# An attention block and a routed feed-forward: the opening, the store of x1, the last chunks and one macro's routing are rearranged

### What does this kernel compute?

```python
x = L0_attn_x                                   # (1, 4096, 256), f32
# attention block, groups of 64 tokens, HID 512, QK 128
normed = layernorm(layernorm(x)) * g + b        # outer norm, then the block's own
hid = silu(normed @ W_h + b_h); v, gate = hid[..., :512], hid[..., 512:]
qk = silu(normed @ W_qk + b_qk)                 # four scaled copies: quad_q, lin_q, quad_k, lin_k
attn = relu(quad_q @ quad_k.T / 64 + rel_bias) ** 2
out = attn @ v + lin_q @ (sum over all tokens of lin_k.T @ v / 4096)
x = x + (gate * out) @ W_out + b_out + layernorm(x)
# feed-forward, 8 experts, two chosen for each token and each of three matrices
xt = layernorm(x)
g = moe(xt, router_gate, w_gate)                # 256 -> 1024
u = moe(xt, router_up, w_up)                    # 256 -> 1024
x = x + moe(silu(g) * u, router_down, w_down)   # 1024 -> 256
```

### Which lines change?

In the opening the first 8 tiles of x are loaded and their statistics taken in two halves of 4 tiles; the other three chunks of x are loaded after the small constants have landed; ScalarE's first norm waits for its two vectors alone, and VectorE makes the bias table and the next chunk's statistics later within the first macro. The store of x1 (4 MB) is cut into four, placed by count of products between the loads of four `w_up` slabs. The last read-back goes in 8 chunks of 2 tiles per half instead of 4 of 4. The sixth macro's (M - 3) norm, turned rows and logits move from ahead of GATE_A's table to behind it, among the gate's first tiles, as those of the last two macros already are; all one-hot batches stand together, and the last macro's input copy gets a buffer of its own (`xn_last`). GATE_B, UP_A and UP_B are routed two tiles later, and the second half of the early gate rows three tiles later.

```diff
 GATE_A, GATE_B, UP_A, UP_B, DOWN_A, DOWN_B = ROUTINGS
-CHUNKS = 4
+CHUNKS = 8
+CHUNK = HT // CHUNKS
+
+LATE = {M - 3: 1, M - 2: 3, M - 1: 5}
...
 EARLY_H = {51 + 3 * n: n for n in range(HELD_H)}
-EARLY_H.update({113 + 3 * n: HELD_H + n for n in range(HELD_H)})
+EARLY_H.update({116 + 3 * n: HELD_H + n for n in range(HELD_H)})
...
-ROUTED_FROM = {GATE_B: 6, UP_A: 18, UP_B: 30, DOWN_A: max(INNER_A) + 1}
+ROUTED_FROM = {GATE_B: 8, UP_A: 20, UP_B: 32, DOWN_A: max(INNER_A) + 1}
 INNER_DOWN = {2 + t: HT + t for t in range(HT)}
...
         y_s.append(cut(INNER))
+        xn_last = y_s[2].rearrange("p (s d) -> p s d", s=SUB)
...
-        FIRST_CONSTS, CONSTS, LATER_CONSTS = 4, 6, 5
+        NORM_CONSTS, FIRST_CONSTS, CONSTS, LATER_CONSTS = 2, 2, 6, 5
...
-            load_x(0)
+            sp.dma_start(x_sb[:, 0:SUB, :], x_v[:, 0:SUB, :]).then_inc(first_x.sem, 16)
+            sp.dma_start(x_sb[:, SUB:8, :], x_v[:, SUB:8, :]).then_inc(chunk_loaded[0].sem, 16)
             sp.dma_start(buckets, bucket_in).then_inc(buckets_loaded.sem, 16)
+            sp.wait_ge(consts_loaded.sem, 16 * CONSTS)
             for c in range(1, 4):
...
+            words = T * D // HELD
             for e in range(HELD):
+                sp.wait_ge(y_mm.sem, 2 + 8 * e)
                 load_slab(SPARE_SLAB + e, e, w_up)
...
                 landed += 1
-            sp.dma_start(x1_d[:, :], x_flat).then_inc(x1_stored.sem, 16)
+                sp.wait_ge(y_mm.sem, 6 + 8 * e)
+                sp.dma_start(x1_d[:, e * words:(e + 1) * words], x_flat[:, e * words:(e + 1) * words])\
+                    .then_inc(x1_stored.sem, 16)
             sp.wait_ge(y_mm.sem, AT[UP, 0])
...
             pool.wait_ge(later_loaded.sem, 16 * LATER_CONSTS)
-            with pool.Fori(0, M // 2) as it:
+            def add_bias(xn, added):
+                alone(pool)
+                pool.tensor_tensor(xn, xn, bo_row.unsqueeze(1).to_broadcast([P, SUB, D]), ALU.add)\
+                    .then_inc(added.sem, 1)
+
+            for b in range(2):
+                pool.wait_ge(xn_ready.sem, xn_ready.after(b))
+                add_bias(xn_s[b], xb_ready)
+            pool.wait_ge(xl_ready.sem, xl_ready.after(0))
+            add_bias(xn_last, xb_last)
+            with pool.Fori(1, M // 2 - 1) as it:
                 for b in range(2):
                     pool.wait_ge(xn_ready.sem, xn_ready.after(it * 2 + b))
-                    alone(pool)
-                    pool.tensor_tensor(xn_s[b], xn_s[b], bo_row.unsqueeze(1).to_broadcast([P, SUB, D]), ALU.add)\
-                        .then_inc(xb_ready.sem, 1)
+                    add_bias(xn_s[b], xb_ready)
+            pool.wait_ge(xn_ready.sem, xn_ready.after(M - 2))
+            add_bias(xn_s[0], xb_ready)
...
-            load(g_col[:, :], ln_g, first_loaded)
-            load(b_col[:, :], ln_b, first_loaded)
+            load(g_col[:, :], ln_g, norm_loaded)
+            load(b_col[:, :], ln_b, norm_loaded)
             load(wqk_sb, w_qk.rearrange("(k p) n -> p k n", p=P), first_loaded)
...
             act.activation(silu_first[:, :], zeros[:, 0:1], ACT.Silu)
-            act.wait_ge(first_loaded.sem, 16 * FIRST_CONSTS)
-            act.wait_ge(consts_loaded.sem, 16 * CONSTS)
+            act.wait_ge(norm_loaded.sem, 16 * NORM_CONSTS)
+
             def two_macros(it):
...
                     act.wait_ge(link_ready.sem, link_ready.room(m))
+                    act.wait_ge(consts_loaded.sem, 16 * CONSTS)
                     act.activation(qk_t, bank[2][:, :], ACT.Silu, bias=bqk_col[:, :]).then_inc(qkt_ready.sem, 1)
...
             act.wait_ge(shift_made.sem, shift_made.after(0))
-            xn_out(0, 0)
-            xn_out(1, 1)
-            with act.Fori(0, M // 2 - 1) as it:
+            xn_out(0, xn_s[0], xn_ready)
+            xn_out(1, xn_s[1], xn_ready)
+            xn_out(M - 1, xn_last, xl_ready)
+            with act.Fori(0, M // 2 - 2) as it:
                 for b in range(2):
...
                     x2_root(m)
-                    xn_out(m + 2, b)
+                    xn_out(m + 2, xn_s[b], xn_ready)
                     x2_out(m)
                     x2_turned(m, (6, 7))
+            x2_root(M - 4)
+            xn_out(M - 2, xn_s[0], xn_ready)
+            x2_out(M - 4)
+            x2_turned(M - 4, (6, 7))
...
-            x2_root(M - 2)
             turned(0)
+            x2_root(M - 3)
             for g in range(ALL):
...
                 if g == 0:
-                    x2_out(M - 2)
-                    x2_root(M - 1)
+                    x2_out(M - 3)
+                    x2_root(M - 2)
                 if g in INNER_A:
...
                 if g == 1:
+                    x2_turned(M - 3, (1, 3))
+                    x2_out(M - 2)
+                    x2_root(M - 1)
+                if g == 3:
                     x2_turned(M - 2, (1, 3))
                     x2_out(M - 1)
-                if g == 3:
+                if g == 5:
                     x2_turned(M - 1, (1, 3))
...
             project(M - 2)
-            turn_x2(M - 3, 6, 7)
             mix(M - 1, 1, M // 2 - 1)
-            logits(M - 3, 6)
...
                 beside(g, g, INNER_A, 1)
-                if g == 1:
-                    turn_x2(M - 2, 1, 3)
-                if g == 2:
-                    logits(M - 2, 1)
-                if g == 3:
-                    turn_x2(M - 1, 1, 3)
-                if g == 4:
-                    logits(M - 1, 1)
+                for m in LATE:
+                    if g == LATE[m]:
+                        turn_x2(m, 1, 3)
+                    if g == LATE[m] + 1:
+                        logits(m, 1)
                 for k, first in ROUTED_FROM.items():
...
                 alone(dve)
-                dve.tensor_copy(mean[:, ds(c * n, n)], mv[:, :, 0])
-                dve.tensor_scalar(root_in[:, 0:n], mv[:, :, 1], EPS, None, ALU.add)
-                dve.tensor_scalar(root_in[:, n:2 * n], mv[:, :, 1], 1.0 + EPS, EPS * EPS, ALU.mult, ALU.add)\
+                dve.tensor_copy(mean[:, ds(c * n, n)], mv[:, 0:n, 0])
+                dve.tensor_scalar(root_in[:, 0:n], mv[:, 0:n, 1], EPS, None, ALU.add)
+                dve.tensor_scalar(root_in[:, n:2 * n], mv[:, 0:n, 1], 1.0 + EPS, EPS * EPS, ALU.mult, ALU.add)\
                     .then_inc(dve_step.sem, 1)
                 dve.wait_ge(dve_step.sem, step.next())
-                inverse_roots()
+                inverse_roots(2 * n)
                 dve.tensor_copy(rstd[:, ds(c * n, n)], inv[:, 0:n])
...
+            dve.wait_ge(first_x.sem, 16)
+            chunk_stats(0, SUB)
+            centred(xh, 0, rstd12).then_inc(xh_ready.sem, 1)
             dve.wait_ge(chunk_loaded[0].sem, chunk_loaded[0].landed(0))
-            chunk_stats(0)
-            centred(xh, 0, rstd12).then_inc(xh_ready.sem, 1)
+            chunk_stats(1, SUB)
...
                                   ALU.add).then_inc(quad_ready.sem, 1)
-                if bias is not None:
-                    bias()
-                if next_chunk is not None:
+                if next_chunk is not None and bias is None:
                     chunk_stats(next_chunk)
...
                 dve.tensor_copy(link_n.rearrange("p s q -> p (s q)"), bank[7][:, :]).then_inc(linkn_ready.sem, 1)
+                if bias is not None:
+                    bias()
                 dve.wait_ge(sim_mm.sem, sim_mm.after(m))
...
                 dve.tensor_tensor(lin_kv, lin_kv, bank[7][:, :], ALU.add).then_inc(kv_used.sem, 1)
-
-            for c in range(1, 4):
+                if bias is not None:
+                    dve.wait_ge(chunk_loaded[1].sem, chunk_loaded[1].landed(0))
+                    chunk_stats(next_chunk)
+
+            first_pass(0, False, 1, bias_table)
+            for c in range(2, 4):
                 dve.wait_ge(chunk_loaded[c].sem, chunk_loaded[c].landed(0))
-            first_pass(0, False, 1, bias_table)
             first_pass(1, False)
...
-            def projected_half(m, b, h):
-                if h == 0:
-                    dve.wait_ge(xb_ready.sem, xb_ready.after(m))
+            def projected_half(m, xn, h, ready=None, count=0):
+                if ready is not None:
+                    dve.wait_ge(ready.sem, count)
                 dve.wait_ge(proj_mm.sem, proj_mm.after(m * 2 + h))
...
                                   bank[4 + h][:, :].rearrange("p (s d) -> p s d", s=2),
-                                  xn_s[b][:, 2 * h:2 * h + 2, :], ALU.add).then_inc(proj_used.sem, 1)
+                                  xn[:, 2 * h:2 * h + 2, :], ALU.add).then_inc(proj_used.sem, 1)
             def projected(m, b):
-                for h in range(2):
-                    projected_half(m, b, h)
+                projected_half(m, xn_s[b], 0, xb_ready, xb_ready.after(m))
+                projected_half(m, xn_s[b], 1)
...
             take_ranks(GATE_A, 7, 0)
-            normalise(M - 3)
-            projected_half(M - 2, 0, 0)
```

(72 more changed lines are left out.)

### What does the profiler show before the change?

One profiled execution on the slowest core, in us unless ns is written; L12 is line 12 of the kernel. 1 busy time (PEld: TensorE's weight loads), 2 busy tenths in 40 slices (PEclk: granted clock), 3 DMA queues, 4 the chain that ended last, 5 costly groups with the idle time before them and its releaser, 6 DMA issues.

```text
span 1332.0 us, 18691 instructions
## 1 busy us (share of the span) xinstructions
PE 1249.2 (94%) x5412; PEld 812.8 (61%) x5412; DVE 595.3 (45%) x1549; ACT 462.0 (35%) x819; POOL 449.7 (34%) x451
## 2 busy tenths in 40 slices
PE   4999999998999999999999997999889999999992
PEld 2445457887544444444455554544779988888882
DVE  6455333558463663223144443464356671113323
ACT  2333441331322222334244444533345532223322
POOL 3000011111322223433443435432567625444430
PEclk9999999999899999999999999999999999999997
DMA  6212255450895449796699999988899956475535
GB/s 216 99 75 118 94 228 199 158 220 17 303 354 192 177 169 327 272 362 245 248 409 408 419 386 372 331 329 284 306 387 371 356 219 189 148 283 170 177 141 201
DMA packets 95603, 331.67 MB, mean 249 GB/s; under 512 B 13824, under 2 KB 27008, under 8 KB 86048
## 3 DMA queue, kind: packets, MB, share of 16 engines
q0 software_dynamic: 38880, 132.28, 28.7%
q1 hardware_dynamic: 25664, 101.41, 20.5%
q10 hardware_dynamic: 30976, 96.90, 18.3%
HBM read 200.65 MB, written 129.89 MB: 248 GB/s over the span
## 4 chain that ended last, share of the span: by engine, by line
PE 78%; DMA 12%; DVE 4%; POOL 2%; issue 2%; ACT 1%; ACTq 0%; DVEq 0%; POOLq 0%; SPq 0%
PE bank L1308 46%; DMA sorted<-arena 8%; PE bank L1282 6%; PE bank L1128 4%; PE bank L1122 4%; PE bank L1194 3%; PE bank L1326 3%; PE bank L1183 2%; DMA arena<-sorted,pos_up 2%; PE bank L1180 2%; PE bank L1150 2%; PE bank L1319 2%; PE bank L1116 1%; PE bank L1103 1%; PE bank L1211 1%
## 5 line engine op out<-in xcount | busy, mean ns | idle before, releaser
L1308 PE MATMUL bank<-arena 128*128 x2272 | 782.5, 490 | 7.6 <-ACT arena L967 5.5
L1308 PEld LDWEIGHTS bank<-arena 128*128 128x128 f32 x2272 | 417.0, 192 | 234.1 <-issue 208.0
L1852 DVE COPY arena<-bank 128x512 f32<-128x512 f32 x142 | 98.0, 690 | 286.4 <-PE bank L1308 185.5
L723 POOL DMA_INDIRECT arena<-x_d,ids x142 | 138.2, 973 | 219.7 <-PE bank L1282 153.0
L988 ACT ACTIVATE arena<-bank 128x512 f32<-128x512 f32 x142 | 84.7, 597 | 334.2 <-PE bank L1308 238.8
L1282 PEld LDWEIGHTS bank<-ident,arena 128*128 128x128 f32 x852 | 105.1, 145 | 64.5 <-issue 56.5
L1282 PE MATMUL bank<-ident,arena 128*128 128x128 f32 x852 | 130.4, 276 | 7.2 <-DMA arena<-x_d,ids 5.3
L967 ACT ACTIVATE arena<-bank 128x256 f32<-128x256 f32 (+1 forms) x213 | 96.5, 453 | 67.8 <-PE bank L1282 66.7
L1936 DVE COPY arena<-bank 128x512 f32<-128x512 f32 x65 | 44.8, 691 | 149.3 <-PE bank L1282 148.6
L782 POOL DMA_INDIRECT y_d<-arena,slots x71 | 71.8, 1011 | 116.7 <-ACT arena L982 110.3
L717 POOL DMA_INDIRECT arena<-inter_d,ids x71 | 71.5, 1007 | 60.4 <-issue 19.2
(11 more groups left out here) (239 smaller groups left out, 1243.8 us busy)
## 6 DMA issues: line engine op xcount, KB each, us to landing
sorted<-arena ACTq DMA_DIRECT2D x142, 512.0 KB, 5.7
arena<-in_w_gate SPq DMA_DIRECT2D x16, 1024.0 KB, 8.8
arena<-in_w_up SPq DMA_DIRECT2D x16, 1024.0 KB, 8.7
inter_d<-arena ACTq DMA_DIRECT2D x32, 512.0 KB, 7.3
gate_d<-arena SPq DMA_DIRECT2D x8, 1024.0 KB, 3.9
v_d<-arena SPq DMA_DIRECT2D x8, 1024.0 KB, 3.9
arena<-gate_d SPq DMA_DIRECT2D x8, 1024.0 KB, 4.8
arena<-v_d SPq DMA_DIRECT2D x8, 1024.0 KB, 6.8
```

The costliest lines, as they stand in the source:

```text
L723: pool.indirect_dma_start(rows_in[b], None, x2_d[0:known, :], indexed(ids[r][:, s:s + 1]))\
L1308: ins = pe.matmul(bank[4 + 2 * (g % 2) + h][:, 0:w], rows_t[g % 2][:, k * P:(k + 1) * P], w_sb_all[:, ds(slab * SLAB + (k * width + h * w) ...
L1852: dve.tensor_copy(y_s[g % Y_SLOTS][:, 512:1024], bank[5 + 2 * (g % 2)][:, :])\
```

### What were the times without the change?

| what | value |
|---|---|
| time, median of 3 runs | 1331.24 us (1328.79 to 1331.95) |
| the profiled execution: its own time / its span | 1333.78 us / 1332.0 us |
| TensorE (matmul) busy | 1249.2 us, 94% of the span |
| VectorE / ScalarE / GpSimd busy | 595.3 / 462.0 / 449.7 us |
| share of the chain that ended last | PE 78%, DMA 12%, DVE 4% |
| TensorE busy, 48 to 330 us | 276.74 of 282 us |
| TensorE busy, 330 to 345 us | 9.24 of 15 us, granted clock 0.77 |
| TensorE busy, 345 to 400 us | 55.00 of 55 us, DMA share 0.91 to 0.94 |
| TensorE busy, 400 to 440 us | 37.22 of 40 us, granted clock 0.96 |
| TensorE busy, 440 to 1200 us | 735.16 of 760 us, DMA share 0.82 |
| TensorE busy, 1300 to 1332 us | 7.74 of 32 us |

### What was expected?

TensorE, busy 94% of the span, was taken to bound nearly everything. Savings of 6, 2, 4.5 and 1.5 us sum to 14, less a discount of 1, for a forecast of 1318 us, range 1311 to 1326.

### Faster or slower?

Faster: a run takes 1.5% less time than it did.

The changed kernel takes 1310.83 us (median, 1307.76 to 1313.13) against 1331.6 us before; the ratio is 0.9845, with a 95% interval of 0.9818 to 0.9871. The profiled executions stand 26.0 us apart (spans 1332.0 and 1306.0 us): the one of after is its fastest, 3.1 us under its median, and the one of before, at 1333.78 us, is 2.2 us above. The traces show where time went, the medians what it is worth.

The account below looks back on a forecast made before the run.

Parts of the forecast that it names:

- the four places that it priced: Opening 6 us, gate's start 2, store of x1 4.5 and end 1.5, in sum 14 us less.
- Opening: First x tiles and their statistics: halved loads start TensorE earlier and remove a wait, net 6 us less.
- 4 for the start: Opening: a 4-tile load lands some 2 us earlier and halved statistics take 1.7 less, so TensorE starts about 4 us sooner.
- 2.56 for a wait: Opening: TensorE's wait of 2.56 us inside the first values goes.
- about 2 for the slow products behind it: Opening: eight products behind the wait took 5.40 us against 3.44 elsewhere; about 2 us of that goes.
- 1.7 for the bias table: Opening: the table on VectorE, now behind the link copy, holds the next macro's products about 1.7 us.
- Gate's start: Before the first gate tiles: the table closes 5 us earlier, but 2.9 us of TensorE work return; net 2 us less.
- Store of x1: Among gate tiles: cut in four between weight loads, it no longer stalls a product store and TensorE; 4.5 us less.
- The discount of 1 us: Taken off the sum of 14 us because the later stretch, with a DMA share of 0.82, may take some back.
- End: Last read-back: half chunks start it over 1 us earlier and halve the last add and store; 1.5 us less.
- The strongest counter-case: Gate's first tiles: delayed product stores stop TensorE several times for 3 to 5 us; 1336 us, slower given 0.03.

### Why was the prediction wrong?

It had the direction and the four places that it priced, and missed the size, 20.8 us for a forecast of 13, because one line of the change had no term in its sum.

**The main cause of the miss is three tiles in GpSimd's order.** The "early gate rows" are gate products that GpSimd gathers back from HBM ahead of their use. The second half of them moved from 113 + 3n to 116 + 3n, and the prediction's sum took this for nothing without giving a reason. Put back alone in the changed kernel it costs 10.0 us (1320.86 against 1310.83). The rest of the change is then worth 10.5 us against the kernel before of the same rounds (1331.31), where the whole sum had 13: without this line the gain would have been a little below the forecast, and well inside its range.

GpSimd issues all gathers in program order. In the kernel before it reaches the first of those rows while TensorE is still at the gate's last product, and waits for that product's store to land: it stands 14.19 us, and then has six more gathers to issue before the four of inner tile 13. Those begin 7 us late; ScalarE waits 8.68 us for them and TensorE 8.78. With only that first pair of gathers put back with its wait, and the arithmetic left in its new place, the waits returned (14.97 us on GpSimd, 9.18 on TensorE) at 1326.7 us. So the place of the wait in the queue is the cause, not the work of the other engines. The Trainium skill, in the opening table of "TensorE: Matmul & The Clock Gate", lists GpSimd's queue as a strict FIFO; the trace agrees, as no gather passed the waiting one. Why the one pair costs more by the medians than all eight put back (1320.86 us) stays open.

**The pieces do not add.** The same shift alone in the kernel before gave 3.4 us. Its trace gains 11.3 us between products 112 and 118 and gives back 6.8 by the end, where the changed kernel loses 0.2 from there. Part of it can be read: a wait of 2.22 us near 906 us where the changed kernel shows under 1 us, and slow products behind two later gaps of TensorE: 3.54 us behind one of 4.15, and 5.40 behind one of 2.02, where the changed kernel has 1.89 behind 3.62 and 3.71 behind 1.32. The kernel before is slow at both places too (behind gaps of 4.60 and 1.89 us). At the second place every run with the other parts of the change, also the one with the early rows put back, has a gap of 1.09 to 1.68 us and gains about 2 to 2.5 us on the kernel before. So some 2 us of the result are a late gain of the other parts, which had no term in the sum either. Why those gaps came out shorter was not isolated and stays open.

**Opening: forecast 6, in the trace 7.1 us** at the start of the second pass. The forecast's own terms (4 for the start, 2.56 for a wait, about 2 for the slow products behind it, less 1.7 for the bias table) add up to 6.9 and were put down as 6. The start came 3.7 us sooner, and the wait and the slow products gave 4.5 together. The 1.7 us charged for the bias table was the mistaken part: `lin_kv`'s eight products cover 3.6 us, so VectorE had read the scores at 38.67 + 0.69 us, just before TensorE was free. In its place 0.7 us were lost earlier, where the sixteen gate products of the first macro took 7.74 us instead of 7.03, and another 0.4 by the start of the second pass. No run isolated the opening; the runs that share it reach the mark 7.1 to 8.3 us sooner than the profiled kernel before, and the kernel before with only the early rows shifted, whose opening is the old one, still does so 1.4 us sooner, so the gain is known to about that much.

**Gate's start: forecast 2, measured nothing for the sixth macro's move.** The first turned tile came 3.8 us further forward (10.9 less 7.1), where 5 were forecast, and the copies show 3 of them lost by product 8, as TensorE then does the moved 2.9 us of work and runs its first tile in 6.18 us instead of 5.20. Putting the sixth macro's norm, turned rows and logits back ahead of the table took 1311.51 us, 0.7 us more with intervals that overlap, and its first gate tile came only 1.25 us later. So this move, named in the title, is worth nothing that can be measured. Of the 3.8 us, 2.1 remained (9.65 less 7.5) with what that run kept, the one-hot batches standing together among it.

**Store of x1: forecast 4.5, right in mechanism and too small.** The lead grew by 4.8 us (7.8 to 12.6) between products 8 and 20. With the store whole and the `w_up` loads beside it not paced, the kernel took 1319.22 us, 8.4 more; its trace shows the same wait (2.41 us and a tile of 5.37). About 2 us more are lost near products 60 to 64 and 2.6 behind product 118; what causes these was not isolated. The discount of 1 us, for gains taken back by later traffic, did not come true here: the later stretch added to the gain.

**End: forecast 1.5, in the trace 1.9 us**, by the time from the last product's copy to the end. The first chunk was weighted 6.85 us after that copy (1290.54 less 1283.69) where it had been 8.90. No run put the chunks back alone, but the five traced kernels with half chunks need 22.3 to 22.9 us there and the two with the old ones 24.2.

**The strongest counter-case,** x1 parts and loads among the gate's first tiles delaying product stores until TensorE stops, did not occur: from 345 to 400 us TensorE has no idle time, and the DMA share is 0.70 where it was 0.91 to 0.94.

The later routing of GATE_B, UP_A and UP_B was not run by itself; what it is worth is not known.

The steps of the traces add up to 7.1 + 0.7 + 4.8 + 0.4 + 11.3 - 0.2 + 1.9 = 26.0 us; the medians give 20.8, and the rest lies in which executions were profiled.

### What carries over to other kernels?

When a diff moves an operation in the program order of a queue that serves several users, look up what that operation waits for, and what stands behind it. Start from the queue's idle time there, here 14.19 us, and follow it to the bounding engine, here 8.78 us of TensorE's idle time; do not price it by the length of the operation, here 0.94 us. Start such a search from the largest waits of the bounding engine in the late stages, and ask of each line of the diff whether it can touch them. Then measure the line both alone and taken out of the whole: here the two gave 3.4 and 10.0 us. Work that only changed its place within a fully busy TensorE gained nothing that could be measured, and the bulk store beside a chain of small stores gained 8.4 us when it and the loads beside it were cut and paced by the products.
